# Scatter of expert rows: plain writes to a scratch table and a read-back, against an adding scatter straight into the output

## The chip, the core and the metric

One NeuronCore of a Trainium2 chip runs the kernel. The metric is the device time of one launch in microseconds (us). Engines: PE multiplies matrices, DVE and ACT do elementwise work, POOL (GpSimd) does elementwise work and issues the indirect DMAs, SP issues plain DMAs.

## The reference

The input is x, 8 x 256 tokens of 128 values (T = 2048 tokens). Two layers follow each other, each with a residual:

```python
x = x + selective_scan_layer(layernorm(x))      # state size 16, 128 channels
x = x + moe(layernorm(x))                       # 8 experts, top 2, capacity 640
# moe: softmax over 8 router logits, the best two per token, their shares renormalised;
#      each expert e takes its tokens (at most 640, those of the largest share):
#      y = (h @ w1[e].T * silu(h @ wg[e].T)) @ w2[e].T        # 128 -> 512 -> 128, float32
#      out[token] += share * y                                # up to two terms per token
```

## The kernel before, in words

Tokens lie as 16 tiles (NT) of 128 partitions by 128 values (D), in 4 chunks (NC) of 4 tiles. The scan layer runs chunk after chunk until about 180 us of the span. Its residual sum stays in SBUF as xt; the normalised rows xn of the second layer go to a DRAM table `rows` (SP, lines 419 to 424).

Then DVE chooses the two experts of each token (`choose`, `shares`), counts tokens per expert (line 711, `fullest`) and, after a branch that all engines take on that number (the search for a threshold runs only if an expert has over 640 tokens), works out for every token its slot in each expert (lines 768 to 802). For each expert e, `one_hot` and `columns` on DVE and `table(e)` on PE (line 1497, 16 matmuls of 30 columns) turn this into a table of the token numbers and shares by slot: 640 slots, 5 tiles (NQ) of 128. `gather_rows(e)` makes the row numbers gid, `scatter_rows(e)` makes the destination rows sid and the weights kw.

The experts run in order 0 to 7. For each: POOL `gather(e)` issues 5 indirect DMAs (line 1231), each of 128 rows of 512 bytes from `rows`; PE transposes them (`turn`, line 1515), multiplies (lines 1523 to 1525, up and gate), ACT and DVE form silu times up (lines 1088, 859), PE multiplies down (line 1544), ACT weighs each tile of 128 rows by kw into ye (`weigh`, line 1104; `weigh_last`, line 1114, for expert 7), and POOL `scatter(e)` issues 5 indirect DMAs (line 1241), one as soon as its tile is weighed. Written out for POOL the order is: gathers 0 to 3; scatter 0, gather 4, scatter 1, gather 5, scatter 2, gather 6, scatter 3, gather 7; scatters 4, 5, 6, 7. POOL issues in this order only. gx and ye have 4 buffers (DEEP).

The destination is a DRAM table `pairs` of 2T rows and 8 x 640 spare rows for empty slots. A token's term from its lower-numbered expert goes to row token, that from its higher one to row T + token (column 5 of the table, from lines 713 to 715), so no row is written twice and no scatter waits for another. The 2T rows are zeroed once by SP (line 412). After the scatters, `pairs` is read back into SBUF (lines 436, 439 and 1125), DVE adds both halves to xt (lines 902 and 898), and SP and ACT store xt to `out` (lines 442 and 1128).

Of the kernel before, what the change touches and what calls it, by code (L numbers as in the profile page):

```python
# [23 lines left out]
F32 = mybir.dt.float32  # L24
F32R = mybir.dt.float32r
BF16 = mybir.dt.bfloat16
# [41 lines left out]
         ("spare1", E * NQ), ("emask", NT * E)]  # L68
# [8 lines left out]
def shape_constants():  # L77

    p = np.arange(P)
    c = {  # L80
        "ident": np.eye(P),
        "ones": np.ones((P, P)),
        "tri": p[:, None] <= p[None, :],
        "blk": (p[:, None] // 16 == p[None, :] // 16) & (p[:, None] % 16 > 0),
        "iota": np.broadcast_to(p[None, :] + 1, (P, P)),
        "wred": (np.arange(P + D - GD)[None, :] == (D - GD) + p[:, None] % GD),
        "dup": p[:, None] % RANK == np.arange(RANK)[None, :],
        "selcol": p[:, None] == 16 * np.arange(E)[None, :],
        "desc": np.broadcast_to(E - np.arange(NT * E) % E, (P, NT * E)),
        "smask": np.broadcast_to(np.arange(E * NT) % NT > 0, (P, E * NT)),  # L90
        "jval": np.broadcast_to(P * (np.arange(E * NT) % NT), (P, E * NT)),
        "q5": np.broadcast_to(np.arange(NQ), (P, NQ)),
        "pval": p[:, None] + 1,
        "emask": np.broadcast_to(np.arange(NT * E) % E > 0, (P, NT * E)),
        "spare1": 2 * T + P * np.arange(E * NQ)[None, :] + p[:, None] + 1,
    }
    return np.concatenate([np.asarray(c[n], np.float32) for n, _ in CONST], axis=1)
# [9 lines left out]
def build(nc, x, wx, wdt, vectors, dskip, w1, wg, w2, consts, jbits, out, rows, pairs):  # L107
    with ExitStack() as ctx:
# [88 lines left out]
        vals = sb("vals", [P, 6, E * NT], BF16)  # L197
# [14 lines left out]
        rq = sb("rq", [P, 2, 6, NT, NQ], BF16)  # L212
        tab = sb("tab", [P, E, 6 * NQ])
        token = sb("token", [P, E, NQ])
        tk = sb("tk", [P, E, 3, NQ])
# [3 lines left out]
        GX0 = taken[0]  # L219
        gx = later(DEEP, NQ, D)  # L220
        assert DEEP * NQ >= NT
# [8 lines left out]

        back = [later(NT, D), ring[:, GX0:GX0 + NT * D].rearrange("p (j d) -> p j d", d=D)]
# [96 lines left out]
        s_scattered = [sem(f"s_scattered{b}") for b in range(DEEP)]  # L328
        s_cleared = sem("s_cleared")
        s_back = [[sem(f"s_back{k}{c}") for c in range(NC)] for k in range(2)]  # L330
        s_result = sem("s_result")
# [9 lines left out]
        outv = out.rearrange("(c j p) d -> c p j d", j=TPC, p=P)  # L341
        pairv = [pairs[k * T:(k + 1) * T, :].rearrange("(c j p) d -> c p j d", j=TPC, p=P) for k in range(2)]
# [49 lines left out]
        def _(sp):  # L392
# [6 lines left out]
            for c in range(NC):  # L399
# [3 lines left out]
                for part, ready in enumerate((s_high, s_low)):  # L403
                    sp.wait_ge(ready, 2 * c + 2)
                    rows_to = slice(64 * part, 64 * part + 64)
                    for half in range(2):
# [5 lines left out]
            nc.sync.dma_start(pairs[0:2 * T, :].rearrange("(q p) d -> p q d", p=P),  # L412
                              zero[:].rearrange("p (o d) -> p o d", o=1).to_broadcast([P, 2 * NT, D])).then_inc(s_cleared, 16)
# [5 lines left out]
            with sp.Fori(0, NC - 1) as c:  # L419
                sp.wait_ge(s_xn2, TPC * c + TPC)  # L420
                nc.sync.dma_start(rowv[c], xn[:, 0:TPC, :]).then_inc(s_rows_stored, 16)
            sp.wait_ge(s_xn2, TPC * (NC - 1) + 1)
# [10 lines left out]
            for b in range(DEEP):  # L433
                sp.wait_ge(s_scattered[b], 16 * NQ * (E // DEEP if b < DEEP - 1 else E // DEEP - 1))
            for c in range(NC):
                nc.sync.dma_start(back[0][:, TPC * c:TPC * (c + 1), :], pairv[0][c]).then_inc(s_back[0][c], 16)
            sp.wait_ge(s_scattered[DEEP - 1], 16 * NQ * (E // DEEP))
            for c in range(0, NC, 2):
                nc.sync.dma_start(back[1][:, TPC * c:TPC * (c + 1), :], pairv[1][c]).then_inc(s_back[1][c], 16)
            for c in range(0, NC, 2):  # L440
                sp.wait_ge(s_result, c + 1)
                nc.sync.dma_start(outv[c], xt[:, TPC * c:TPC * (c + 1), :]).then_inc(s_out_stored, 16)
            sp.wait_ge(s_out_stored, 16 * NC)
            sp.wait_ge(s_rows_stored, 16 * NC)

        @blk.vector
        def _(dve):
# [256 lines left out]
            def ej(a):  # L705
# [6 lines left out]

            ch.link(v.tensor_tensor_scan(rb[:, 7, :], cc("emask"), rb[:, 9, :], 0.0, ALU.mult, ALU.add))
            ch.link(v.tensor_tensor(rb[:, 8, :], rb[:, 7, :], rb[:, 9, :], ALU.subtract))
            ch.mark(v.tensor_scalar(vals[:, 5, :].rearrange("p (e j) -> p e j", j=NT), R[8].rearrange("p j e -> p e j"),
                                    float(T), None, ALU.mult))
# [92 lines left out]
            def columns(e):  # L809

                ch.link(v.tensor_tensor(q1[:, e % 2], qq[:, bass.ts(e, NT)].unsqueeze(2).to_broadcast([P, NT, NQ]),
                                        cc("q5").rearrange("p (o q) -> p o q", o=1).to_broadcast([P, NT, NQ]), ALU.is_equal))
                v.tensor_tensor(rq[:, e % 2], q1[:, e % 2].unsqueeze(1).to_broadcast([P, 6, NT, NQ]),
                                vals[:, :, bass.ts(e, NT)].unsqueeze(3).to_broadcast([P, 6, NT, NQ]),
                                ALU.mult).then_inc(s_columns, 1)

            def gather_rows(e):

                dve.wait_ge(s_table, e + 1)
                ch.link(v.tensor_copy(tab[:, e, :], psum[:, 7, 0:6 * NQ]))  # L820
                ch.link(v.tensor_tensor(token[:, e, :], tab[:, e, 0:NQ], tab[:, e, NQ:2 * NQ], ALU.add))
                v.tensor_scalar(gid[:, e, :], token[:, e, :], -1.0, 0.0, ALU.add, ALU.max).then_inc(s_gather_ids, 1)

            def scatter_rows(e):

                ch.mark(v.scalar_tensor_tensor(tk[:, e, 0, :], tab[:, e, 0:NQ], 0.0,
                                               cc("spare1")[:, e * NQ:(e + 1) * NQ], ALU.is_equal, ALU.mult))
                ch.mark(v.tensor_tensor(tk[:, e, 2, :], tab[:, e, 5 * NQ:6 * NQ], token[:, e, :], ALU.add))
                ch.link(v.tensor_tensor(tk[:, e, 1, :], tab[:, e, 2 * NQ:3 * NQ], tab[:, e, 3 * NQ:4 * NQ], ALU.add))
                v.scalar_tensor_tensor(sid[:, e, :], tk[:, e, 0, :], -1.0, tk[:, e, 2, :], ALU.add, ALU.add).then_inc(s_scatter_ids, 1)  # L830
                v.tensor_tensor(kw[:, e, :], tab[:, e, 4 * NQ:5 * NQ], tk[:, e, 1, :], ALU.add).then_inc(s_scatter_ids, 1)
# [60 lines left out]
            for k in range(2):  # L892
                for c in range(NC):
                    js = slice(TPC * c, TPC * (c + 1))
                    dve.wait_ge(s_back[k][c], 16)
                    if k:
                        ch.until(lower[c])
                        v.tensor_tensor(xt[:, js, :], xt[:, js, :], back[1][:, js, :], ALU.add).then_inc(s_result, 1)
                    else:
                        if c == 0:  # L900
                            lower = []
                        lower.append(ch.mark(v.tensor_tensor(xt[:, js, :], xt[:, js, :], back[0][:, js, :], ALU.add)))
# [3 lines left out]
        def _(act):  # L906
# [191 lines left out]
            def weigh(e, q):  # L1098
                if q == 0:
                    act.wait_ge(s_scatter_ids, 2 * e + 2)  # L1100
                    act.wait_ge(s_down, e + 1)
                    if e >= DEEP:
                        act.wait_ge(s_scattered[e % DEEP], 16 * NQ * (e // DEEP))
# [3 lines left out]
            def weigh_last(e, tiles):  # L1107

                if 0 in tiles:
                    act.wait_ge(s_scatter_ids, 2 * e + 2)  # L1110
                    act.wait_ge(s_scattered[e % DEEP], 16 * NQ * (e // DEEP))
# [11 lines left out]
            act.wait_ge(s_scattered[DEEP - 1], 16 * NQ * (E // DEEP))  # L1123
            for c in range(1, NC, 2):
                nc.scalar.dma_start(back[1][:, TPC * c:TPC * (c + 1), :], pairv[1][c]).then_inc(s_back[1][c], 16)
            for c in range(1, NC, 2):
                act.wait_ge(s_result, c + 1)
                nc.scalar.dma_start(outv[c], xt[:, TPC * c:TPC * (c + 1), :]).then_inc(s_out_stored, 16)
# [3 lines left out]
        def _(pool):  # L1132
# [102 lines left out]
            def scatter(e):  # L1235

                pool.wait_ge(s_scatter_ids, 2 * e + 2)
                for q in range(NQ):
                    pool.wait_ge(s_weighed, NQ * e + q + 1)
                    plain(pool)  # L1240
                    g.indirect_dma_start(out=pairs, out_offset=bass.IndirectOffsetOnAxis(ap=sid[:, e, q:q + 1], axis=0),  # L1241
                                         in_=ye[:, e % DEEP, q, :], in_offset=None).then_inc(s_scattered[e % DEEP], 16)

            pool.wait_ge(s_rows_stored, 16 * NC)
            pool.wait_ge(s_cleared, 16)
# [10 lines left out]
        def _(pe):  # L1256
# [233 lines left out]
            def table(e, first=False):  # L1490
# [3 lines left out]
                for j in range(NT):  # L1494
                    if first:
                        pe.wait_ge(s_first_one_hot, j + 1)
                    ins = mm(psum[:, 7, 0:6 * NQ], oh[:, e % 2, j, :], rq[:, e % 2, :, j, :], start=(j == 0),  # L1497
# [130 lines left out]
```

## Time and profile before

| what | value |
|---|---|
| median of 3 runs | 333.07 us (332.46 to 333.58) |
| the profiled execution's own time | 332.46 us |
| its span, from first to last instruction | 330.6 us |
| mean granted PE clock | 0.917 |
| PE, DVE, ACT, POOL busy | 80%, 80%, 40%, 58% of the span |
| DMA | 24.28 MB, mean 73 GB/s |

The time of a run lies 1.9 us over the span of its profile. Busy shares are means over all stages: POOL multiplies in the scan stage and only issues indirect DMAs from 204 us on, so that its work there has to be read from the timeline.

### The profile page before, as it was taken

How to read it: one execution, taken by the hardware profiler on the slowest of the kernel's cores; microseconds unless marked ns; L12 is line 12 of the kernel's file. 1: busy time of each engine (PE TensorE's matmuls, PEld its weight loads, DVE VectorE, ACT ScalarE, POOL GpSimd, SP SyncE). 2: the span in 40 equal slices, each digit the busy share in tenths (PEclk: the TensorE clock that was granted, in tenths of full speed). 3: DMA queues.
4: the chain of work that ended last, by engine and by line, in shares of the span. 5: the costliest groups of instructions: out<-in, count | busy, mean ns of one | idle time of the engine just before them, and what ended most of it. 6: DMA issues, size and time to landing. Idle time of an engine off the chain costs nothing.

```text
span 330.6 us, 4799 instructions
## 1 busy us (share of the span) xinstructions
PE 264.2 (80%) x1432; PEld 188.6 (57%) x1432; DVE 263.3 (80%) x618; ACT 131.3 (40%) x270; POOL 192.4 (58%) x152
## 2 busy tenths in 40 slices
PE   5789999649749977976697258689999999999820
PEld 3335444225326433543446136579999999999810
DVE  1699599999999999999999889684887887555333
ACT  3175796305433443343311300143553554654410
POOL 1454926599747664656572502777567777772640
PEclk9996799759998997999899659999999999999985
DMA  8005002526940001000100200224243343320168
GB/s 233 8 1 127 0 2 66 125 45 153 284 167 21 0 0 31 0 0 0 32 0 0 86 12 8 51 48 122 73 127 101 100 145 93 108 80 26 45 187 230
DMA packets 23958, 24.28 MB, mean 73 GB/s; under 512 B 2752, under 2 KB 17408, under 8 KB 23936
## 3 DMA queue, kind: packets, MB, share of 16 engines
q1 hardware_dynamic: 18752, 17.53, 18.9%
q0 software_dynamic: 2560, 5.25, 6.1%
q10 hardware_dynamic: 2624, 1.24, 1.4%
q8 instruction: 10, 0.16, 0.2%
q14 instruction: 12, 0.10, 0.1%
HBM read 13.00 MB, written 6.82 MB: 60 GB/s over the span
## 4 chain that ended last, share of the span: by engine, by line
PE 44%; DVE 24%; issue 11%; POOL 8%; ACT 5%; DMA 5%; DVEq 1%; ACTq 1%; POOLq 0%; SPq 0%
PE psum L1544 11%; DVE ring L550 6%; PE psum L1523 5%; PE psum L1525 5%; PE psum L1524 5%; POOL ring L1177 5%; DVE psum L540 4%; PE psum L1370 3%; PE psum L1332 3%; PE psum L1286 2%; DMA small<-in_small 1%; PE psum L1276 1%; POOL parts L1162 1%; PE psum L1497 1%; DMA ring<-pairs 1%
## 5 line engine op out<-in xcount | busy, mean ns | idle before, releaser
L1177 POOL TENSOR_TENSOR ring<-ring,cbc 128x1024 f32<-128x1024 f32 x31 | 73.1, 2361 | 43.7 <-DVE ring L550 42.4
L1332 PE MATMUL psum<-stack,sel_r 128*128 (+1 forms) x120 | 50.8, 522 | 25.1 <-DVE ring L550 23.1
L1370 PE MATMUL psum<-ring,cst 128*128 128x512 f32 x128 | 66.4, 647 | 0.9 <-POOL ring L1177 0.9
L550 DVE TENSOR_TENSOR_SCAN ring<-ring,psum 128x1024 f32<-128x1024 f32 x25 | 57.1, 2285 | 1.6
L1231 POOL DMA_INDIRECT ring<-rows,gid x40 | 38.8, 971 | 31.3 <-issue 24.8
L982 ACT ACTIVATE ring<-psum,nega 128x510 f32<-128x510 f32 x64 | 40.4, 680 | 36.7 <-PE psum L1332 34.8
L1332 PEld LDWEIGHTS psum<-stack,sel_r 128*128 128x128 f32 x120 | 22.1, 201 | 51.2 <-DVE ring L550 23.5
L1241 POOL DMA_INDIRECT pairs<-ring,sid x40 | 40.1, 1004 | 18.8 <-issue 15.4
L859 DVE TENSOR_TENSOR ring<-psum,ring 128x320 f32<-128x320 f32 x64 | 31.3, 491 | 21.9 <-ACT ring L1088 17.0
L1088 ACT ACTIVATE ring<-psum 128x320 f32<-128x320 f32 x64 | 27.9, 437 | 38.0 <-PE psum L1525 38.0
L1523 PE MATMUL psum<-stack 128*128 128x320 f32 x128 | 40.9, 319 | 0.5 <-ACT ring L1088 0.5
L1544 PE MATMUL psum<-w_s,ring 128*128 128x128 f32 x320 | 39.6, 277 | 1.1 <-DVE ring L859 1.1
L1370 PEld LDWEIGHTS psum<-ring,cst 128*128 128x128 f32 x128 | 25.8, 209 | 24.4 <-issue 20.2
L1524 PE MATMUL psum<-stack 128*128 128x320 f32 x128 | 39.5, 309 | 0.0
L1525 PE MATMUL psum<-stack 128*128 128x320 f32 x128 | 39.5, 309 | 0.0
L1544 PEld LDWEIGHTS psum<-w_s,ring 128*128 128x128 f32 x320 | 37.5, 192 | 1.5 <-DVE ring L859 1.3
L1304 PE MATMUL psum<-zero 128*128 128x256 bf16 x182 | 27.0, 311 | 6.4 <-DMA cst<-in_consts 3.8
L540 DVE TENSOR_TENSOR psum<-psum,bbc 128x512 f32<-128x512 f32 x50 | 31.7, 680 | 0.0
L1304 PEld LDWEIGHTS psum<-zero 128*128 128x128 bf16 x182 | 19.7, 111 | 13.1 <-issue 5.2
L807 DVE TENSOR_SCALAR ring<-iota_b,r 128x128 bf16<-128x128 bf16 x128 | 25.3, 268 | 0.0
L1523 PEld LDWEIGHTS psum<-stack 128*128 128x128 f32 x128 | 24.0, 188 | 1.2 <-issue 0.8
L1524 PEld LDWEIGHTS psum<-stack 128*128 128x128 f32 x128 | 24.1, 189 | 0.0
(187 smaller groups left out, 357.1 us busy)
## 6 DMA issues: line engine op xcount, KB each, us to landing
stack<-parts SPq DMA_DIRECT2D x16, 256.0 KB, 3.8
pairs<-zero SPq DMA_DIRECT2D x1, 2048.0 KB, 12.3
win_s<-in_wg SPq DMA_DIRECT2D x8, 256.0 KB, 3.2
win_s<-in_w SPq DMA_DIRECT2D x8, 256.0 KB, 3.9
w_s<-in_w SPq DMA_DIRECT2D x8, 256.0 KB, 2.8
ring<-pairs SPq DMA_DIRECT2D x6, 256.0 KB, 4.1
xt<-in_x SPq DMA_DIRECT2D x4, 256.0 KB, 4.4
rows<-xn SPq DMA_DIRECT2D x4, 256.0 KB, 2.3
```

What stands on the lines that cost most here:

```text
L540: v.tensor_tensor(dst, src, bbc[:, bass.ts(c, CH)], ALU.mult).then_inc(s_input, 1)
L550: v.tensor_tensor_scan(hh[:, s].rearrange("p a b -> p (a b)"), da[:, s].rearrange("p a b -> p (a b)"), inputs.rearrange("p a b -> p (a b)" ...
L982: a.activation(dst[:, :, 1:], src[:, :, 1:], ACT.Exp, scale=nega[:, g:g + 1]).then_inc(s_decay, 1)
L1177: g.tensor_tensor(hc[:, s], hh[:, s], cb, ALU.mult).then_inc(s_product, 1)
L1241: g.indirect_dma_start(out=pairs, out_offset=bass.IndirectOffsetOnAxis(ap=sid[:, e, q:q + 1], axis=0), in_=ye[:, e % DEEP, q, :], in_offse ...
L1304: mm(bank(junk, 2 * D), z[:, 0:P], z, start=True, stop=True)
L1332: ins = mm(bank(to), sel, stack[:, half, kind, bass.ts(c, CH)], start=True, stop=True)
L1370: ins = mm(bank(YB), wred[:, o:o + D], hc[:, s, k, :], start=(grp == 0), stop=(grp == NG - 1))
L1523: mm(out_, win_p[:, b, 0, k, fs], xe_p[:, b, 0, cs], start=True, stop=False)
L1524: mm(out_, win_p[:, b, 0, k, fs], xe_p[:, b, 1, cs], start=False, stop=False)
L1525: return mm(out_, win_p[:, b, 1, k, fs], xe_p[:, b, 0, cs], start=False, stop=True)
L1544: ins = mm(place, hT[:, b, f, q * P:(q + 1) * P], w2_s[:, b, f, :], start=(f == 0), stop=(f == FC - 1))
```

## The change

The scatters add into `out` instead of writing to `pairs`. `out` gets CAP = 640 spare rows behind its T rows, zeroed by SP; SP stores each chunk of xt to `out` during the scan layer; POOL waits for those stores before its first gather, and before the first scatter of each expert but the first it waits until all scatters of the experts before have landed. `pairs`, column 5 of the table and its three DVE instructions, the read-back, the eight DVE adds and the final stores are gone. The host takes the first T rows of `out`.

```diff
-        vals = sb("vals", [P, 6, E * NT], BF16)
+        vals = sb("vals", [P, 5, E * NT], BF16)
@@ sync
             sp.wait_ge(s_pool_consts, 1)
-            nc.sync.dma_start(pairs[0:2 * T, :].rearrange("(q p) d -> p q d", p=P),
-                              zero[:].rearrange("p (o d) -> p o d", o=1).to_broadcast([P, 2 * NT, D])).then_inc(s_cleared, 16)
+            nc.sync.dma_start(out[T:T + CAP, :].rearrange("(q p) d -> p q d", p=P),
+                              zero[:].rearrange("p (o d) -> p o d", o=1).to_broadcast([P, NQ, D])).then_inc(s_out_stored, 16)
...
             with sp.Fori(0, NC - 1) as c:
+                sp.wait_ge(s_x2, c + 1)
+                nc.sync.dma_start(outv[c], xt[:, bass.ts(c, TPC), :]).then_inc(s_out_stored, 16)
                 sp.wait_ge(s_xn2, TPC * c + TPC)
                 nc.sync.dma_start(rowv[c], xn[:, 0:TPC, :]).then_inc(s_rows_stored, 16)
+            sp.wait_ge(s_x2, NC)
+            nc.sync.dma_start(outv[NC - 1], xt[:, TPC * (NC - 1):, :]).then_inc(s_out_stored, 16)
...
-            for b in range(DEEP):
-                sp.wait_ge(s_scattered[b], 16 * NQ * (E // DEEP if b < DEEP - 1 else E // DEEP - 1))
-            for c in range(NC):
-                nc.sync.dma_start(back[0][:, TPC * c:TPC * (c + 1), :], pairv[0][c]).then_inc(s_back[0][c], 16)
-            sp.wait_ge(s_scattered[DEEP - 1], 16 * NQ * (E // DEEP))
-            for c in range(0, NC, 2):
-                nc.sync.dma_start(back[1][:, TPC * c:TPC * (c + 1), :], pairv[1][c]).then_inc(s_back[1][c], 16)
-            for c in range(0, NC, 2):
-                sp.wait_ge(s_result, c + 1)
-                nc.sync.dma_start(outv[c], xt[:, TPC * c:TPC * (c + 1), :]).then_inc(s_out_stored, 16)
-            sp.wait_ge(s_out_stored, 16 * NC)
+            sp.wait_ge(s_out_stored, 16 * (NC + 1))
             sp.wait_ge(s_rows_stored, 16 * NC)
+            sp.wait_ge(s_scattered, 16 * E * NQ)
@@ vector
-            ch.link(v.tensor_tensor_scan(rb[:, 7, :], cc("emask"), rb[:, 9, :], 0.0, ALU.mult, ALU.add))
-            ch.link(v.tensor_tensor(rb[:, 8, :], rb[:, 7, :], rb[:, 9, :], ALU.subtract))
-            ch.mark(v.tensor_scalar(vals[:, 5, :].rearrange("p (e j) -> p e j", j=NT), R[8].rearrange("p j e -> p e j"),
-                                    float(T), None, ALU.mult))
...
-            for k in range(2):
-                for c in range(NC):
-                    js = slice(TPC * c, TPC * (c + 1))
-                    dve.wait_ge(s_back[k][c], 16)
...
@@ scalar (weigh)
-                        act.wait_ge(s_scattered[e % DEEP], 16 * NQ * (e // DEEP))
+                        act.wait_ge(s_scattered, 16 * NQ * (e - DEEP + 1))
@@ gpsimd
                 for q in range(NQ):
                     pool.wait_ge(s_weighed, NQ * e + q + 1)
+
+                    if q == 0 and e:
+                        pool.wait_ge(s_scattered, 16 * NQ * e)
                     plain(pool)
-                    g.indirect_dma_start(out=pairs, out_offset=bass.IndirectOffsetOnAxis(ap=sid[:, e, q:q + 1], axis=0),
-                                         in_=ye[:, e % DEEP, q, :], in_offset=None).then_inc(s_scattered[e % DEEP], 16)
+                    g.indirect_dma_start(out=out, out_offset=bass.IndirectOffsetOnAxis(ap=sid[:, e, q:q + 1], axis=0),
+                                         in_=ye[:, e % DEEP, q, :], in_offset=None, compute_op=ALU.add
+                                         ).then_inc(s_scattered, 16)
 
             pool.wait_ge(s_rows_stored, 16 * NC)
-            pool.wait_ge(s_cleared, 16)
+            pool.wait_ge(s_out_stored, 16 * (NC + 1))
```

In the same way `columns` and `table` work on 5 instead of 6 columns per tile (400 instead of 480 elements, 25 instead of 30), and `scatter_rows` has one instruction less (line 828).

## Rows read from the trace of the kernel before

**Rows 1.** The page: span, and busy time of two engines.

```profile
span 330.6 us, 4799 instructions
PE 264.2 (80%) x1432; PEld 188.6 (57%) x1432; DVE 263.3 (80%) x618; ACT 131.3 (40%) x270; POOL 192.4 (58%) x152
```

**Rows 2.** Chain that ended last, 286 to 331 us: start, duration, what.

```profile
315.97 0.38 ACT ring L1114
...
317.89 2.24 DMA pairs<-ring,sid
320.14 0.36 SPq L439
320.55 4.67 DMA ring<-pairs
...
325.85 0.69 DVEq L108
```

**Rows 3.** Timeline of POOL, 284 to 320 us: start, duration, instruction, idle before.

```profile
286.68 1.00 POOL L1241 DMA_INDIRECT pairs<-ring,sid  x1 [0.30 <-issue]
...
293.50 0.96 POOL L1241 DMA_INDIRECT pairs<-ring,sid  x1 [0.31 <-ACT ring L1104]
...
305.31 0.96 POOL L1241 DMA_INDIRECT pairs<-ring,sid  x1 [5.75 <-issue]
...
310.39 0.97 POOL L1241 DMA_INDIRECT pairs<-ring,sid  x1 [0.30 <-issue]
312.57 0.97 POOL L1241 DMA_INDIRECT pairs<-ring,sid  x1 [1.21 <-ACT ring L1114]
```

**Rows 4.** Timeline of POOL, 229 to 250 us.

```profile
241.43 0.98 POOL L1231 DMA_INDIRECT ring<-rows,gid  x1 [4.51 <-DVE gid L822]
```

**Rows 5.** Timeline of DVE, 192.7 to 196 us.

```profile
193.09 0.16 DVE L711 TENSOR_REDUCE fullest<-lim 128x1 int32<-128x8 f32 x1
193.16 0.41 DVE L713 TENSOR_TENSOR_SCAN rb<-cst,rb 128x128 f32<-128x128 f32 x1
...
193.94 0.27 DVE L715 TENSOR_SCALAR vals<-rb 128x128 bf16<-128x128 f32 x1
195.17 0.42 DVE L768 TENSOR_TENSOR_SCAN rb<-cst,psum 128x128 f32<-128x128 f32 x1 [0.96 <-issue]
```

**Rows 6.** Timeline of PE, 193 to 195 us.

```profile
194.28 1.03 PE L1304 MATMUL psum<-zero 128*128 128x256 bf16 x4 [2.56 <-issue]
```

**Rows 7.** Groups of instructions by line, DVE, 182 to 204 us: count, busy, mean ns.

```profile
L813 DVE TENSOR_TENSOR rq<-q,vals 128x480 bf16<-128x480 bf16 x1 | 0.7, 657 | 0.0
```

**Rows 8.** DMA issues by line: count, KB each, us to landing.

```profile
pairs<-zero SPq DMA_DIRECT2D x1, 2048.0 KB, 12.3
...
out<-xt SPq DMA_DIRECT2D x2, 256.0 KB, 2.5
```

**Rows 9.** Timeline of all engines, 172 to 209 us: one row of DVE, one of SP.

```profile
178.44 0.17 DVE L569 TENSOR_SCALAR sm<-mv 128x4 f32<-128x4 f32 x1
...
182.18 0.38 SPq L424 DMA_DIRECT2D rows<-xn  x1
```

**Rows 10.** Lines 1241 and 1231: duration ns min/median/max; then time to landing.

```profile
L1241 POOL DMA_INDIRECT pairs<-ring,sid x40: 963/970/1379, 230.8 to 317.9; - x40
DMA to landing us min/median/max: 2.2/2.2/3.4
```

**Rows 11.** The same for the gathers of line 1231.

```profile
L1231 POOL DMA_INDIRECT ring<-rows,gid x40: 940/945/1297, 204.3 to 285.4; - x40
DMA to landing us min/median/max: 2.4/2.9/4.2
```

**Rows 12.** Timeline of PE, 299 to 302 us: the last expert's transposes.

```profile
299.40 0.71 PE L1515 MATMUL psum<-cst,ring 128*128 128x128 f32 x5
```

**Rows 13.** What writes the tensor out: line 1128, then time to landing of all four stores.

```profile
L1128 ACTq DMA_DIRECT2D out<-xt x2: 385/386/388, 324.9 to 326.6; - x2
...
DMA to landing us min/median/max: 2.4/2.6/3.7
```

More of the change, by code:

```diff
@@ L67 @@
          ("selcol", E), ("desc", NT * E), ("smask", E * NT), ("jval", E * NT), ("q5", NQ), ("pval", 1),
-         ("spare1", E * NQ), ("emask", NT * E)]
+         ("spare1", NQ)]
 COFF, _o = {}, 0
@@ L93, in shape_constants @@
         "pval": p[:, None] + 1,
-        "emask": np.broadcast_to(np.arange(NT * E) % E > 0, (P, NT * E)),
-        "spare1": 2 * T + P * np.arange(E * NQ)[None, :] + p[:, None] + 1,
+        "spare1": T + P * np.arange(NQ)[None, :] + p[:, None] + 1,
     }
@@ L104, in search_bits, with build @@
     return np.concatenate(cols, axis=1).astype(np.int32)
-def build(nc, x, wx, wdt, vectors, dskip, w1, wg, w2, consts, jbits, out, rows, pairs):
+def build(nc, x, wx, wdt, vectors, dskip, w1, wg, w2, consts, jbits, out, rows):
     with ExitStack() as ctx:
@@ L211, in build @@
         q1 = sb("q1", [P, 2, NT, NQ], BF16)
-        rq = sb("rq", [P, 2, 6, NT, NQ], BF16)
-        tab = sb("tab", [P, E, 6 * NQ])
+        rq = sb("rq", [P, 2, 5, NT, NQ], BF16)
+        tab = sb("tab", [P, E, 5 * NQ])
         token = sb("token", [P, E, NQ])
-        tk = sb("tk", [P, E, 3, NQ])
+        tk = sb("tk", [P, E, 2, NQ])
         gid = sb("gid", [P, E, NQ], I32)
@@ L218, in build @@
         kw = sb("kw", [P, E, NQ])
-        GX0 = taken[0]
         gx = later(DEEP, NQ, D)
-        assert DEEP * NQ >= NT
         stack_flat = stack[:].rearrange("p h k t -> p (h k t)")
@@ L229, in build @@
         ye = later(DEEP, NQ, D)
-        back = [later(NT, D), ring[:, GX0:GX0 + NT * D].rearrange("p (j d) -> p j d", d=D)]
         zero = sb("zero", [P, D])
@@ L327, in build @@
         s_weighed = sem("s_weighed")
[L328 to L331, printed above, removed]
+        s_scattered = sem("s_scattered")
         s_x = [sem(f"s_x_chunk{c}") for c in range(NC)]
@@ L340, in build @@
         xv = x.rearrange("(c j p) d -> c p j d", j=TPC, p=P)
-        outv = out.rearrange("(c j p) d -> c p j d", j=TPC, p=P)
-        pairv = [pairs[k * T:(k + 1) * T, :].rearrange("(c j p) d -> c p j d", j=TPC, p=P) for k in range(2)]
+        outv = out[0:T, :].rearrange("(c j p) d -> c p j d", j=TPC, p=P)
         rowv = rows.rearrange("(c j p) d -> c p j d", j=TPC, p=P)
@@ L812, in columns @@
                                         cc("q5").rearrange("p (o q) -> p o q", o=1).to_broadcast([P, NT, NQ]), ALU.is_equal))
-                v.tensor_tensor(rq[:, e % 2], q1[:, e % 2].unsqueeze(1).to_broadcast([P, 6, NT, NQ]),
-                                vals[:, :, bass.ts(e, NT)].unsqueeze(3).to_broadcast([P, 6, NT, NQ]),
+                v.tensor_tensor(rq[:, e % 2], q1[:, e % 2].unsqueeze(1).to_broadcast([P, 5, NT, NQ]),
+                                vals[:, :, bass.ts(e, NT)].unsqueeze(3).to_broadcast([P, 5, NT, NQ]),
                                 ALU.mult).then_inc(s_columns, 1)
@@ L819, in gather_rows @@
                 dve.wait_ge(s_table, e + 1)
-                ch.link(v.tensor_copy(tab[:, e, :], psum[:, 7, 0:6 * NQ]))
+                ch.link(v.tensor_copy(tab[:, e, :], psum[:, 7, 0:5 * NQ]))
                 ch.link(v.tensor_tensor(token[:, e, :], tab[:, e, 0:NQ], tab[:, e, NQ:2 * NQ], ALU.add))
@@ L824, in scatter_rows @@
             def scatter_rows(e):
-                ch.mark(v.scalar_tensor_tensor(tk[:, e, 0, :], tab[:, e, 0:NQ], 0.0,
-                                               cc("spare1")[:, e * NQ:(e + 1) * NQ], ALU.is_equal, ALU.mult))
-                ch.mark(v.tensor_tensor(tk[:, e, 2, :], tab[:, e, 5 * NQ:6 * NQ], token[:, e, :], ALU.add))
+                ch.mark(v.scalar_tensor_tensor(tk[:, e, 0, :], tab[:, e, 0:NQ], 0.0, cc("spare1"), ALU.is_equal, ALU.mult))
                 ch.link(v.tensor_tensor(tk[:, e, 1, :], tab[:, e, 2 * NQ:3 * NQ], tab[:, e, 3 * NQ:4 * NQ], ALU.add))
-                v.scalar_tensor_tensor(sid[:, e, :], tk[:, e, 0, :], -1.0, tk[:, e, 2, :], ALU.add, ALU.add).then_inc(s_scatter_ids, 1)
+                v.scalar_tensor_tensor(sid[:, e, :], tk[:, e, 0, :], -1.0, token[:, e, :], ALU.add, ALU.add).then_inc(s_scatter_ids, 1)
                 v.tensor_tensor(kw[:, e, :], tab[:, e, 4 * NQ:5 * NQ], tk[:, e, 1, :], ALU.add).then_inc(s_scatter_ids, 1)
@@ L891, in _ @@
                 expert(e, e % 2)
-            for k in range(2):
-                for c in range(NC):
-                    js = slice(TPC * c, TPC * (c + 1))
-                    dve.wait_ge(s_back[k][c], 16)
[L896 to L902, printed above, removed]
         @blk.scalar
@@ L1110, in weigh_last @@
                     act.wait_ge(s_scatter_ids, 2 * e + 2)
-                    act.wait_ge(s_scattered[e % DEEP], 16 * NQ * (e // DEEP))
+                    act.wait_ge(s_scattered, 16 * NQ * (e - DEEP + 1))
                 for q in tiles:
@@ L1122, in _ @@
             weigh_last(E - 1, range(2, NQ))
[L1123 to L1128, printed above, removed]
         @blk.gpsimd
@@ L1496, in table @@
                         pe.wait_ge(s_first_one_hot, j + 1)
-                    ins = mm(psum[:, 7, 0:6 * NQ], oh[:, e % 2, j, :], rq[:, e % 2, :, j, :], start=(j == 0),
+                    ins = mm(psum[:, 7, 0:5 * NQ], oh[:, e % 2, j, :], rq[:, e % 2, :, j, :], start=(j == 0),
                              stop=(j == NT - 1))
@@ L1620 @@
     ap = {k: nc.dram_tensor("in_" + k, a.shape, mybir.dt.from_np(a.dtype), kind="ExternalInput").ap() for k, a in arrays.items()}
-    out = nc.dram_tensor("out", [T, D], F32, kind="ExternalOutput").ap()
-    pairs = nc.dram_tensor("pairs", [2 * T + E * CAP, D], F32, kind="Internal").ap()
+    out = nc.dram_tensor("out", [T + CAP, D], F32, kind="ExternalOutput").ap()
     rows = nc.dram_tensor("rows", [T, D], F32, kind="Internal").ap()
     build(nc, ap["x"], ap["wx"], ap["wdt"], ap["small"], ap["dskip"], ap["w1"], ap["wg"], ap["w2"], ap["consts"],
-          ap["jbits"], out, rows, pairs)
+          ap["jbits"], out, rows)
     r = run_bass_kernel_spmd(nc, [{"in_" + k: a for k, a in arrays.items()}], core_ids=[0])
-    return r.results[0]["out"].reshape(BATCH, SEQ, D)
+    return r.results[0]["out"][:T].reshape(BATCH, SEQ, D)
```

## The prediction

> **What bounds the kernel now.** I read the page first, then the chain that ended last, then the timelines of the engines on it. The page [rows 1] shows PE and DVE at 80% and POOL at 58%, which alone would make POOL harmless. The chain [rows 2] shows two stages. Until 316.35 us it is the expert stage, PE with ACT's last weighing at its end; behind that comes a tail without PE: the last two scatters issued by POOL, the last one's landing (317.89 to 320.14), the second half of `pairs` read back (320.55, 4.67 us), the add, and the last store. From the landing to the end of the span that is 330.6 - 320.14 = 10.5 us, and the change removes all of it.
>
> The timeline of POOL [rows 3, 4] then shows what the busy share hid. From 241.43 us, when gather 4 begins, POOL issues one indirect DMA after another with 0.3 us between them, 20 gathers and 15 scatters (experts 1 to 3) up to 286.68 us, then scatters 4 and 5. It is idle again only for 5.75 us ahead of 305.31. So POOL is the second chain, and it has little room in exactly the instruction that the change alters.
>
> **What goes.** (1) The tail, 10.5 us, all on the path. (2) Lines 713 to 715: DVE runs them from 193.16 to 194.21 behind `fullest` (line 711, ended 193.25) and reaches line 768 at 195.17 [rows 5]. PE gets through the same branch on `fullest` at 194.28 [rows 6], 1.03 us after 193.25. DVE without the three would do about the same: 194.3 to 194.5 instead of 195.17, so I take 0.8 us (bounds 0, if the register load sets 195.17, and 1.05, their whole stretch). (3) `columns` works on 400 instead of 480 elements: 0.66 us x 80/480 = 0.1 us [rows 7], once on the path, ahead of table 0; for the other experts it, the narrower matmuls and the missing line 828 lie beside PE's work and count nothing. So gather 0 and everything behind it starts 0.9 us earlier. (4) The clearing shrinks from 2 MB, 12.3 us to landing at 80 us [rows 8], to a sixth; nothing waits for it: 0.
>
> **What is added ahead of the experts.** Four stores of 256 KB. The last can go when line 569 is done, 178.61 us, and its like takes 2.5 us to land [rows 8]: 181.1 us, before the last rows store is issued at 182.18 [rows 9] and 23 us before the first gather at 204.3 [rows 11]. The three others have a whole chunk of the scan each. The new wait ahead of the first gather costs 0; if the store delayed the rows store behind it, over 15 us would still cover it.
>
> **What the adding scatter costs.** No row of the trace shows one, and two numbers decide: x, by which POOL's instruction grows over the plain scatter's 0.97 us, and L, from its start to its landing, now 2.2 us [rows 10]. Below, x = 0, the plain scatter. Above, x = 0.945, a whole gather instruction on top [rows 11], since adding means reading 128 listed rows and writing them. The plain scatter has the writing side already and a gather is half reading, half writing; the reading half is what comes on top, so I take half a gather, x = 0.47, an issue of 1.44 us. Behind the instruction a scatter needs 2.2 - 0.97 = 1.23 us to land, a gather, which reads memory, 2.9 - 0.95 = 1.95 us. The adding scatter needs at least the 1.95 and at most both in a row, 3.18. With 0.97 + 0.47 = 1.44 us ahead that is L = 3.4 to 4.6; I take 4.0.
>
> The page "DMA: Bandwidth & Descriptors" of the Trainium skill (section "Anatomy of one DMA — SWDGE (gpsimd) path") says of the generation of descriptors: "You can emit a lot of descriptors before the incremental cost shows up"; by it x would be near 0, which is the first rival below. The trace, with 0.945 us for gathers and 0.970 for scatters, cannot tell these apart, as both have one read and one write for each row.
>
> **What the new wait costs.** Ahead of scatter e, POOL waits for the landing of scatter e - 1. For experts 1 to 4 a gather of 5 x 1.25 us (0.945 each and 0.30 between) lies between the two, longer than L: 0. Queued behind a waiting POOL are only its own later gathers and scatters. For experts 5, 6 and 7 nothing lies between: each now starts L + 0.3 us (the pause that POOL makes after each release) after the last issue of the one before.
>
> **The sum.** The 5x of scatter 0 vanish in the 4.51 us of idle time ahead of gather 4 [rows 4]. Scatters 1 to 3 add 15x ahead of scatter 4, which starts at 286.68 - 0.9 + 15x = 285.8 + 15x. Gather 7's last issue lies one step of 1.25 us ahead of that and lands 2.9 us later: with x = 0.47 at 294.5, before its transposes at 299.40 - 0.9 = 298.5 [rows 12]; so PE's own chain stays whole and expert 7 is weighed at 316.35 - 0.9 = 315.4 us. But POOL is no longer ready for it. From first to last issue a scatter takes 310.39 - 305.31 = 5.1 us [rows 3], now 5.1 + 4x. Four of them, each with its landing, and three pauses: 285.8 + 15x + 4 x (5.1 + 4x + L) + 0.9 = 307.1 + 31x + 4L. With x = 0.47 and L = 4.0: 307.1 + 14.6 + 16.0 = 337.7 us, and 0.3 us for the end (the last store before, issued at 326.6, needs up to 3.7 us, which leaves 0.3 to 330.6 [rows 13]). Span 338.0 us, against 330.6. The profiled execution took 332.46 us, 1.86 over its span: 339.9; it lies 0.6 us under the median of the runs shown, so I say **340 us**, 2.1% slower.
>
> The tail that goes gives back 10.5 us and the router 0.9; POOL takes 18.8. POOL's chain is late from the moment that its 5.75 us of slack and the 1.21 us at 312.57 are used.
>
> **The rivals.**
> A, the adding scatter is issued as cheaply as the plain one: x at most 0.1, L about 3.2. Then PE still sets scatter 6 (305.31 - 0.9 = 304.4), and only scatter 7's wait bites: with x = 0.05, last issue of 6 at 309.7, landed 312.9, scatter 7 from 313.2, its last issue 318.5, landed 321.7, span 322.0, time 323.9, median 324.5. This is the case on the other side. Its place is POOL's instruction at line 1241, and it decides from where 307.4 + 31x + 4L falls under 330.6; with L = 3.53 + x that is x = 0.26, with the lower L (2.93 + x) 0.33: an issue of 1.23 to 1.30 us instead of 0.97. For it: gather and scatter take nearly the same time though the one reads memory and the other writes it, so a part of the 0.97 is fixed. Against it: 128 more row reads must be set up by the same instruction.
> B, a whole gather on top: x = 0.945, L = 5.1: 307.4 + 29.3 + 20.4 = 357.1, time 359. Gather 7 would also come 3 us late for PE, hidden behind POOL.
> C, cheap to issue but slow to land: x = 0, L = 6: 307.4 + 24 = 331.4, time 333.3, the wait in place of the read-back and nothing gained. Against it: gathers land within 4.2 us at worst.
> D, the change brings the 10.5 + 0.9 us in full (319.2 span, 321 us) would need x = 0 and the plain L of 2.2, an addition for nothing; I see no row for it.
>
> **How the numbers follow.** The forecast (x 0.33 to 0.65) has 0.50, from 334 to 347 us. B and what lies towards it 0.13, over 347. A with D 0.29, 321 to 331. C and the strip around the break-even 0.08. This kernel's runs spread by some 0.3%, which is the bound for "same": faster 0.30, same 0.07, slower 0.63. The range reaches to 323 below, which takes in A's own number, and to 354 above, three quarters of the way to B.
>
> **What would show it.** In the changed kernel's profile: the mean of the scatter instruction (1.44 us), its landing (4.0 us), line 768 of before starting at 194.4 and the first gather at 203.4; POOL without idle time from 240.5 to the end but for waits on its own landings; scatter 4 at about 292.8 and scatter 7 at about 321 though expert 7 is weighed by 315.4; PE idle behind that. It is wrong if the instruction takes under 1.25 us (then faster), if POOL sits idle ahead of scatter 6 waiting for ACT, or if L stays near 2.2.

## The result, and the profile after

The change makes the kernel slower: 345.79 us median (345.46 to 348.39, 4 runs) against 333.2 us, a ratio of 1.0394 with a 95% interval of 1.0347 to 1.0441, or 12.6 us. The forecast was 340 us. The profiled execution took 347.88 us with a span of 345.3 us. Every ratio here and below compares executions in the faster of the two states that the chip shows, and each kernel is compared with executions of the kernel before from the same session.

The page of the changed kernel, cut to the span and the two parts that answer [rows 1]:

```profile
span 345.3 us, 4779 instructions
PE 266.5 (77%) x1432; PEld 188.7 (55%) x1432; DVE 255.4 (74%) x599; ACT 131.8 (38%) x270; POOL 215.3 (62%) x152
...
PE   5879998679689868895882496899999999994000
...
POOL 2445627699647565673744027777787887856862
```

POOL is busy for 22.9 us more, and of the engines only POOL still works in the last slices. PE's clock is not the cause. From 200 to 316 us of the span the granted clock is 1.00 in both profiles (its level of 2.4 GHz), and PE is busy for 110.6 us of that stretch before and 111.0 us after. The mean over the span is lower in the changed kernel (0.887 against 0.917) because more of the span lies behind PE's last matmul, and the granted clock of that stretch, 316 to 345 us, is 0.54, close to the lower level of 1.2 GHz. The chain that ended last, 300 to 346 us (start, duration, what), answers [rows 2]:

```profile
306.01 0.37 ACT ring L1072
306.38 0.54 issue
306.94 0.19 issue
307.13 0.36 POOL out L1206
...
314.56 3.34 DMA out<-ring,sid
318.03 0.54 issue
318.59 0.19 issue
318.78 0.36 POOL out L1206
...
326.21 3.41 DMA out<-ring,sid
```

From here on the chain is POOL's: issues, a landing, a pause, issues. The first row, an ACT instruction, is a wrong turn of the view, as shown below. Line 1206 is the adding scatter. Its instructions and their landings, which answer [rows 10]:

```profile
L1206 POOL DMA_INDIRECT out<-ring,sid x40: 1552/1554/1804, 230.9 to 337.9; - x40
...
DMA to landing us min/median/max: 3.2/3.4/5.0
```

So x = 1.554 - 0.970 = 0.58 us (forecast 0.47) and L = 3.4 us (forecast 4.0). The timeline of POOL, with the rows that answer [rows 3, 4]:

```profile
241.41 1.02 POOL L1193 DMA_INDIRECT ring<-rows,gid  x1 [1.45 <-DVE gid L803]
...
295.38 1.62 POOL L1206 DMA_INDIRECT out<-ring,sid  x1 [0.30 <-issue]
...
302.91 1.55 POOL L1206 DMA_INDIRECT out<-ring,sid  x1 [0.31 <-issue]
307.13 1.55 POOL L1206 DMA_INDIRECT out<-ring,sid  x1 [2.67 <-ACT ring L1072]
...
314.56 1.55 POOL L1206 DMA_INDIRECT out<-ring,sid  x1 [0.30 <-issue]
318.78 1.55 POOL L1206 DMA_INDIRECT out<-ring,sid  x1 [2.66 <-DMA out<-ring,sid]
...
330.50 1.55 POOL L1206 DMA_INDIRECT out<-ring,sid  x1 [2.74 <-DMA out<-ring,sid]
...
337.93 1.56 POOL L1206 DMA_INDIRECT out<-ring,sid  x1 [0.30 <-issue]
```

The first issues of scatters 4 to 7 stand at 295.38, 307.13, 318.78 and 330.50: about 11.7 us for each expert. The profile puts the wait ahead of 307.13 down to ACT, whose instruction ended at 306.38. That instruction weighs a tile of expert 6, though, and scatter 5 needs one of expert 5, which ACT had weighed by 292.4:

```profile
292.02 0.36 ACT L1072 ACTIVATE ring<-psum,kw 128x128 f32<-128x128 f32 x1
```

The other thing that scatter 5 waits for is the landing of scatter 4, whose last issue stands at 302.91: 302.91 + 3.4 = 306.3, and with the same 0.8 to 0.9 us behind it as at the two later waits that is 307.1. So POOL's chain runs unbroken from scatter 1 on, and the 5.75 us of idle time ahead of scatter 6 are gone.

The prediction did not foresee one thing: the last scatter is issued at 337.93 and has landed by 341.3, and the span ends at 345.3. The line with which all engines finish (line 107 there, 108 before), in the changed kernel:

```profile
L107 POOLq DRAIN  x1: 12183/12183/12183, 332.9 to 332.9; - x1
L107 SPq COMPARE_BRANCH  x1: 38/38/38, 341.4 to 341.4; - x1
...
L107 SPq EVENT_SEMAPHORE  x1: 17/17/17, 345.2 to 345.2; - x1
```

and in the kernel before:

```profile
L108 POOLq DRAIN  x1: 8572/8572/8572, 316.9 to 316.9; - x1
...
L108 SPq COMPARE_BRANCH  x1: 43/43/43, 330.3 to 330.3; - x1
```

SP has seen all landings at 341.4 and then waits 3.7 us for POOL, whose drain runs to 332.9 + 12.2 = 345.1, 5.6 us past the end of its last issue (339.5). The profile lets the drain start while POOL still issues scatters, so only its end is read here. In the kernel before it ran to 316.9 + 8.6 = 325.5, 6.6 us past its last issue's end (318.9), under the tail of read-back, adds and stores, which ended at 330.3. What the change took off the end uncovered it.

### The profile page after: what moved, and what is told of

The parts are those of the page before. It is cut to its first block, busy times and chain, and to the rows that moved or that the text cites. A ratio compares the mean times of both kernels' runs of the same rounds, so it can differ in the third digit from the quotient of the medians.

```text
span 345.3 us, 4779 instructions
## 1 busy us (share of the span) xinstructions
PE 266.5 (77%) x1432; PEld 188.7 (55%) x1432; DVE 255.4 (74%) x599; ACT 131.8 (38%) x270; POOL 215.3 (62%) x152
## 3 DMA queue, kind: packets, MB, share of 16 engines
q0 software_dynamic: 7040, 5.25, 12.3%
## 4 chain that ended last, share of the span: by engine, by line
PE 35%; DVE 24%; issue 17%; POOL 12%; DMA 4%; ACT 4%; POOLq 1%; DVEq 1%; ACTq 0%
PE psum L1510 9%; DVE psum L526 6%; DVE ring L536 5%; PE psum L1489 5%; PE psum L1491 5%; PE psum L1490 5%; POOL ring L1139 5%; POOL out L1206 4%; DMA out<-ring,sid 2%; PE psum L1298 2%; PE psum L1270 2%; POOL parts L1124 1%; PE psum L1463 1%; DMA small<-in_small 1%; DVE sm L559 1%
## 5 line engine op out<-in xcount | busy, mean ns | idle before, releaser
L1206 POOL DMA_INDIRECT out<-ring,sid x40 | 63.0, 1575 | 19.3 <-issue 11.0
L1298 PE MATMUL psum<-stack,sel_r 128*128 (+1 forms) x120 | 52.2, 532 | 23.2 <-DVE ring L536 20.9
L1336 PE MATMUL psum<-ring,cst 128*128 128x512 f32 x128 | 67.2, 650 | 1.9 <-POOL ring L1139 1.4
```

The costliest lines, as they stand in the source:

```text
L1206: g.indirect_dma_start(out=out, out_offset=bass.IndirectOffsetOnAxis(ap=sid[:, e, q:q + 1], axis=0), in_=ye[:, e % DEEP, q, :], in_offset= ...
L1298: ins = mm(bank(to), sel, stack[:, half, kind, bass.ts(c, CH)], start=True, stop=True)
L1336: ins = mm(bank(YB), wred[:, o:o + D], hc[:, s, k, :], start=(grp == 0), stop=(grp == NG - 1))
```

## The experiments

The theory: the loss is POOL's chain, made of 35 longer instructions (scatters 1 to 7) and, because they make POOL late, of three landings; the end is set by POOL's drain. The rivals: the new wait between experts is the cost by itself; the end is the last landing.

**1. The adding scatter alone, in the kernel before.**

```diff
-            nc.sync.dma_start(pairs[0:2 * T, :].rearrange("(q p) d -> p q d", p=P),
-                              zero[:].rearrange("p (o d) -> p o d", o=1).to_broadcast([P, 2 * NT, D])).then_inc(s_cleared, 16)
+            nc.sync.dma_start(pairs.rearrange("(q p) d -> p q d", p=P),
+                              zero[:].rearrange("p (o d) -> p o d", o=1).to_broadcast([P, 2 * NT + E * NQ, D])).then_inc(s_cleared, 16)
...
-                                         in_=ye[:, e % DEEP, q, :], in_offset=None).then_inc(s_scattered[e % DEEP], 16)
+                                         in_=ye[:, e % DEEP, q, :], in_offset=None, compute_op=ALU.add
+                                         ).then_inc(s_scattered[e % DEEP], 16)
```

> The kernel before with the adding scatter alone: it adds into the scratch table (all of it zeroed first), without the wait between experts and with the read-back. Theory (POOL's instruction is what costs: 1.55 us instead of 0.97, x = 0.58): scatters 1 to 3 put off scatter 4 by 15 x 0.58 = 8.7 us to 295.4, twenty issues of 1.86 us follow back to back, last one at 330.6, landed 3.4 us later at 334.0, and the tail of 10.5 us behind it: span about 344.5, time 346, 4% over the kernel before. Rival (the new wait between experts is what costs, POOL has room for longer instructions): within 1% of 333.

Measured: 347.74 us, ratio 1.0431 (1.037 to 1.0492), span 345.4. The chain that ended last, 326 to 346 us:

```profile
329.83 1.55 POOL pairs L1241
331.38 0.30 issue
331.69 3.22 DMA pairs<-ring,sid
334.91 0.02 issue
334.93 0.36 SPq L439
335.29 0.04 issue
335.34 4.67 DMA ring<-pairs
```

The last issue comes at 331.69 instead of 317.89 [rows 2], 13.8 us later, with no wait added. The larger zeroing is no part of this: the first scatter stands at 230.8 us as in the kernel before [rows 10]. The addition alone makes the kernel slower by some 4%; that POOL had room for it is refuted.

**2. The wait alone, in the kernel before.**

```diff
                     pool.wait_ge(s_weighed, NQ * e + q + 1)
+                    if q == 0 and e:
+                        pool.wait_ge(s_scattered[(e - 1) % DEEP], 16 * NQ * ((e - 1) // DEEP + 1))
                     plain(pool)
```

> The kernel before with the wait between experts alone, scatters plain: scatter 5 starts after 292.2 + 2.2 + 0.9 = 295.3 and is done long before scatter 6 (305.3, set by ACT); scatter 7 starts at 310.4 + 2.2 + 0.9 = 313.5 instead of 312.6. Theory: 0.7 to 0.9 us more, +0.2 to 0.3%, time 333.9. Rival (the wait is the main cost): 5 us or more.

Measured: 333.35 us, ratio 1.002 (0.9982 to 1.0057). The interval holds both no change and the 0.7 to 0.9 us expected, and leaves out 5 us. The timeline of its POOL shows the wait at work:

```profile
290.75 0.97 POOL L1243 DMA_INDIRECT pairs<-ring,sid  x1 [0.31 <-issue]
293.86 0.97 POOL L1243 DMA_INDIRECT pairs<-ring,sid  x1 [2.14 <-ACT ring L1104]
...
303.84 0.97 POOL L1243 DMA_INDIRECT pairs<-ring,sid  x1 [3.90 <-ACT ring L1104]
...
308.94 0.97 POOL L1243 DMA_INDIRECT pairs<-ring,sid  x1 [0.30 <-issue]
312.05 0.97 POOL L1243 DMA_INDIRECT pairs<-ring,sid  x1 [2.14 <-DMA pairs<-ring,sid]
```

Scatter 5 is held up by 1.8 us and the idle time ahead of scatter 6 shrinks from 5.75 to 3.90 us: paid out of slack. Scatter 7 waits 2.14 instead of 1.21 us.

**3. Both, in the kernel before** (the edits of 1 and 2).

> The kernel before with both: the adding scatter into the zeroed scratch table and the wait between experts. Theory: POOL-bound from scatter 4 at 295.4, each following expert 4 x 1.86 + 3.4 + 0.9 = 11.7 us, last landing about 341.3, tail of 10.5 behind it: span 352, time 354, 6% over. So wait and addition together cost more than both alone (+13 and +1), since the landing shows only when POOL is late. Rival (costs simply add up): 347.

Measured: 354.2 us, ratio 1.0606 (1.0547 to 1.0664), span 353.4, last issue at 339.82. With the addition the wait costs 1.75 points more (6.06 against 4.31%, some 6 us), without it 0.2. In the trace POOL sits idle for 2.52, 2.63 and 2.55 us ahead of scatters 5 to 7, where it paused 0.30 us without the wait, 6.8 us in all: a wait that slack paid for is on the path once POOL is late. The rival "costs simply add up" (347) is out. From here to the changed kernel (1.0394) the gain of the removed tail is 2.1 points, 7 us, and not the 10.5 that the tail is long.

**4. The changed kernel with a plain scatter.**

```diff
-                                         in_=ye[:, e % DEEP, q, :], in_offset=None, compute_op=ALU.add
+                                         in_=ye[:, e % DEEP, q, :], in_offset=None
```

> The changed kernel with a plain scatter to the same rows of out, so the addition is left out; waits kept. Theory (addition = the loss, and the end is set by POOL's drain some 5.8 us after its last issue, not by the landing): last issue at about 318.6, ended 319.6, drain to 325.4; span 325.5, time 327.5, 1.7% faster than before. Rival (the end is the last landing plus 0.3): last landing 320.8, span 321, time 323.

Measured: 327.55 us, ratio 0.9809 (0.9753 to 0.9864), span 327.0. This kernel leaves out the sum, as later rows overwrite earlier ones, so it is a measurement and no replacement. Its scatter instruction and its finishing line:

```profile
L1206 POOL DMA_INDIRECT out<-ring,sid x40: 965/969/1377, 231.2 to 319.1; - x40
...
L107 POOLq DRAIN  x1: 9320/9320/9320, 317.4 to 317.4; - x1
L107 SPq COMPARE_BRANCH  x1: 38/38/38, 321.5 to 321.5; - x1
```

All has landed at 321.5, the drain ends at 326.7, 6.6 us past the last issue's end (320.1). So everything in the change but the addition makes the kernel 1.9% faster (1.4 to 2.5), with the uncovered drain already in it; the addition costs the rest, 18 us between the two medians.

**5. More work at the end, under the drain.**

```diff
             sp.wait_ge(s_scattered, 16 * E * NQ)
+            nc.sync.dma_start(xt[:, 0:TPC, :], outv[0]).then_inc(s_late_read, 16)
+            sp.wait_ge(s_late_read, 16)
```

> The changed kernel, and SP reads 256 KB of out back into SBUF after the last scatter has landed and waits for it, 3 to 4 us of added work at the very end. Theory (the end is POOL's drain, which runs on until 5.6 us after its last issue, 3.8 us after the last landing): nothing or at most 0.5 us more than the changed kernel, which took 345.8. Rival (the last landing sets the end and the rest is an epilogue): the full 3 to 4 us more.

Measured: 346.86 us, ratio 1.0408 (1.0336 to 1.0481) against 1.0394 for the changed kernel: 0.5 us more, within both intervals, where 3 to 4 us would be 1%. One SP row of its timeline, and its finishing line:

```profile
340.62 0.41 SPq L432 DMA_DIRECT2D xt<-out  x1
```

```profile
L107 POOLq DRAIN  x1: 12185/12185/12185, 332.1 to 332.1; - x1
L107 SPq COMPARE_BRANCH  x1: 38/38/38, 343.5 to 343.5; - x1
```

The read is issued at 340.62 and done by 343.5; the drain ends at 344.3. Some 2.9 us of work at the very end are free, in the trace as in the times.

**6. What the price of an addition hangs on.** Five kernels scatter less, so that their instruction and landing can be read, from one execution each: half the rows or a quarter, adding or plain, and half the columns. They leave out the rest of the rows or columns.

```diff
-ap=sid[:, e, q:q + 1], axis=0), in_=ye[:, e % DEEP, q, :]
+ap=sid[0:64, e, q:q + 1], axis=0), in_=ye[0:64, e % DEEP, q, :]       # half; [0:32] for a quarter
```

> The changed kernel scatters only rows 0 to 63 of each tile (half of the rows are left out). Theory (the instruction's time is by row, x = 0.58 us for 128 rows or 4.5 ns each): 1.55 us falls to between 0.78 (all of it by row) and 1.26 (only x by row). Rival (an addition has a fixed price per instruction): stays at 1.5 or above.

> The kernel before scatters only rows 0 to 63 of each tile, plain (the other half is left out). With 64 rows the adding instruction took 1.40 instead of 1.55 us, so 0.15 us for 64 rows. Theory (an addition has a fixed price and a small one by row; plain rows cost about half of an adding row): plain falls from 0.97 by 0.04 to 0.10 us, to 0.87 to 0.93. Rival (rows cost the same in both, all of x is fixed): 0.82. Its span is that of before within 1 us, as the tail is unchanged.

> The changed kernel scatters only rows 0 to 31 of each tile (three quarters are left out). A line through 1.55 us at 128 rows and 1.40 at 64 gives 1.32 us at 32 rows. Theory (fixed price plus a price by row): 1.30 to 1.34. Rival (the price comes in steps, by engine or packet): 1.40 or under 1.25.

> The kernel before scatters only rows 0 to 31 of each tile, plain (three quarters are left out). Theory: on a line with 0.97 us at 128 rows, 0.85 to 0.92, and the distance to the adding one of 32 rows, the fixed part of x, is 0.4 us or more of the 0.58. Rival (x is by row): the distance falls to a quarter, 0.15 us.

For half the columns:

```diff
-out=out, ... in_=ye[:, e % DEEP, q, :]
+out=narrow, ... in_=ye[:, e % DEEP, q, 0:D // 2]        # narrow: a DRAM table of 64 columns, zeroed by SP at the start
```

> The changed kernel adds only 64 of the 128 columns of each row, 256 bytes instead of 512, into a narrower scratch table (the other half is left out). Theory (by row, not by byte): the instruction stays at 1.55 us, its landing shortens by a few tenths at most. Rival (by byte): 1.2 us or less.

| rows of 512 bytes | adding, us (median) | plain, us | difference x | landing, adding / plain |
|---|---|---|---|---|
| 128 | 1.554 | 0.970 | 0.58 | 3.4 / 2.2 |
| 64 | 1.401 | 0.897 | 0.50 | 3.0 / 2.1 |
| 32 | 1.302 | 0.868 | 0.43 | 2.6 (one row) / 2.0 |
| 128 of 256 bytes | 1.554 | | | 3.2 / |

The same line for the two kernels of 64 rows, adding and plain:

```profile
L1206 POOL DMA_INDIRECT out<-ring,sid x40: 1392/1401/1822, 227.9 to 329.7; - x40
```

```profile
L1241 POOL DMA_INDIRECT pairs<-ring,sid x40: 892/897/1268, 232.2 to 319.4; - x40
```

And for 32 rows, adding, with the landing as its chain shows it, and plain:

```profile
L1206 POOL DMA_INDIRECT out<-ring,sid x40: 1301/1302/1807, 229.4 to 328.0; - x40
...
318.06 2.63 DMA out<-ring,sid
...
L1241 POOL DMA_INDIRECT pairs<-ring,sid x40: 859/868/1131, 232.1 to 319.2; - x40
```

Rows of 256 or 512 bytes take the same instruction time. My expectation for half the rows missed: I had looked for 0.78 to 1.26 us and found 1.40. Lines through 32 and 128 rows, adding and plain, leave x = 0.38 us at no rows at all, and 0.20 us come from the 128 rows. So by this estimate, which reaches beyond the 32 rows measured, two thirds of what an addition adds are a price per instruction. The expectations for the other three kernels with fewer rows, written after that miss, held for the instruction; the span of the plain one with 64 rows, 332.2 us, lies 1.6 us above the kernel before's where 1 us was expected.

**7. A shorter tail for the kernel before:** the second read-back, the adds and the stores in 8 pieces instead of 4 (FINE = 8, TPF = NT // FINE = 2 tiles each; `pairf` and `outf` are the views of `pairs` and `out` in such pieces, and ACT's loops over the odd pieces change alike).

```diff
-            for c in range(0, NC, 2):
-                nc.sync.dma_start(back[1][:, TPC * c:TPC * (c + 1), :], pairv[1][c]).then_inc(s_back[1][c], 16)
+            for c in range(0, FINE, 2):
+                nc.sync.dma_start(back[1][:, TPF * c:TPF * (c + 1), :], pairf[c]).then_inc(s_back[1][c], 16)
...
-                nc.sync.dma_start(outv[c], xt[:, TPC * c:TPC * (c + 1), :]).then_inc(s_out_stored, 16)
+                nc.sync.dma_start(outf[c], xt[:, TPF * c:TPF * (c + 1), :]).then_inc(s_out_stored, 16)
```

> The kernel before with the last part of its tail in 8 pieces instead of 4 (read-back of the second half of the scratch table, add, store). The last add handles 2 tiles instead of 4 (0.35 instead of 0.69 us) and the last store 128 KB; against it twice as many issues of 0.4 to 0.5 us per queue. Theory: 0.3 to 0.8 us less, 332.5 us. Rival (transfers of the 1 MB set it, issues get in the way): no gain or 0.5 us more.

Measured: ratio 1.0005 (0.9957 to 1.0054). The times show no gain, but the interval, 1.6 us to either side, cannot rule out the 0.3 to 0.8 us expected, and in the one profile the stretch from the last landing (318.2) to the end (327.8) is 9.6 instead of 10.5 us. Whether it helps stays open. Of the kernels run here only that of experiment 4 is faster than the kernel before, and it leaves out the sum.

## Why the prediction was right or wrong, step by step

- **The mechanism held up to the last landing, and failed behind it.** POOL is the second chain, a longer scatter uses up its 5.75 us, and from scatter 4 on POOL sets the end. Expert 7 is weighed by 316.4 us (forecast 315.4), and PE's own chain stays whole: its last transposes stand at 299.6 us (forecast 298.5).
- **x, the instruction: 0.58, forecast 0.47.** Half a gather came near for a wrong reason. The reading half of a gather was thought of as work by row; by the estimate of experiment 6 two thirds of x do not depend on rows. From gather 4 to the first issue of scatter 4 it is 295.38 - 241.41 = 54.0 us instead of 52.3, +1.7 us.
- **L, the landing: 3.4, forecast 4.0** (bounds 3.4 to 4.6, at x = 0.47). Less its instruction it is 1.85 us, next to a gather's 1.66 in the same profile (landing 2.6) and 1.95 in the one before, and far from the 3.18 of both in a row. Four times 0.6: -2.4 us.
- **The pause behind a wait: 0.9, forecast 0.3.** From last issue to next first issue it is 318.78 - 314.56 = 4.22 us, 3.34 of them to the landing. The chain shows the rest as pieces of "issue" of 0.54 and 0.19 us. The 0.3 us in the timeline is the pause between instructions that had nothing to wait for. Three times 0.6: +1.7 us; the longer instructions within scatters 4 to 7 add 1.9.
- **The end: 4.0 us behind the last landing, forecast 0.3.** This is the step that failed. The prediction took over the 0.3 us that stood behind the last store of the kernel before and did not ask what else ended there; POOL's drain was in the trace of before, ending at 325.5 us, 5 us ahead of the end, hidden by the tail that the change removes. Experiment 5 shows that it is the drain and not an epilogue behind the landing. +3.7 us, the largest single miss.
- **The router: forecast 0.9 us earlier.** From the end of `fullest` to the scan behind the branch:

```profile
193.97 0.16 DVE L697 TENSOR_REDUCE fullest<-lim 128x1 int32<-128x8 f32 x1
195.40 0.42 DVE L749 TENSOR_TENSOR_SCAN rb<-cst,psum 128x128 f32<-128x128 f32 x1 [1.26 <-issue]
```

  That is 1.27 us instead of the 1.92 of [rows 5], so 0.65 was gained (0.8 forecast), and `columns` took 0.57 instead of 0.66 us. But this profile reached `fullest` 0.9 us later than the one of before, the first gather starts at 204.5 us (forecast 203.4), and gather 4 at 241.41 as before: +0.9 against the sum. The scan stage was already 0.9 us behind at 67 us of the span, ahead of every instruction that the change touches, and over the profiles of all kernels here the first gather lies anywhere from 201.5 to 205.7 us. This is how far two profiles differ before anything was changed, and part of what a sum against one of them cannot hit.
- **The sum:** 338.0 + 1.7 - 2.4 + 1.7 + 1.9 + 3.7 + 0.9 = 345.5, against a span of 345.3. The timed median, 345.8 us, is 5.8 above the 340 forecast, less than the 7.3 us between the spans because the profiled execution, at 347.88 us, lies above the median. Part of the agreement is luck: the landing was put 2.4 us too long, against 9.9 us of misses the other way.
- **One slip within the prediction.** "Scatter 7 at about 321" does not follow from its own sum, which gives 292.8 + 3 x (5.1 + 4 x 0.47 + 4.0) + 0.9 = 326.7; measured were 330.50. The time was worked out without it.
- **Rival A** (cheap to issue) would have had its time: experiment 4, with x = 0, took 327.55 us, against 324.5 in the prediction, which left out the drain. Its condition, x at most 0.1, did not come about. The Trainium skill ("DMA: Bandwidth & Descriptors", section "Anatomy of one DMA — SWDGE (gpsimd) path") says that many descriptors can be emitted before their cost shows, by which x would be near 0. The trace agrees for plain rows, where 96 more cost 0.10 us, and not for the addition, which costs 0.58 us. **B** (x = 0.945) put x 0.36 us too high, and **C** (slow landing) did not occur: L was 3.4, not 6.
- **The crossing** at an instruction of 1.23 to 1.30 us left out the drain (3.7 us) and the longer pauses (1.7). With these, and with the landing 1.85 us behind the instruction, which makes L = 2.82 + x, the prediction's 307.4 + 31x + 4L becomes 324.1 + 35x and falls under 330.6 at x = 0.19. So the crossing lies near 1.16 us, an estimate that no run tried.

## What to carry to other kernels

An engine's mean busy share (58%) says nothing of its room in the stage that a change lengthens: read its timeline there, count its idle time, and set the number of instructions times the growth against it. A wait that costs next to nothing while the waiting engine has slack (here 0.2%, within the noise) costs nearly its full length once that engine is late (6 us for three), so price a new wait and a longer instruction together. When a change cuts off a tail, list all that ended under the tail, the closing drain of each engine too: the latest of these is the new end.

## What the runs showed of the hardware

- An adding indirect DMA of 128 rows keeps POOL for 1.55 us instead of 0.97, and also for 1.55 us when its rows have 256 bytes instead of 512. It lands 3.4 us after its start instead of 2.2.
- It also moves in smaller packets. Of the queue of the indirect DMAs the pages say, changed kernel and then the one with 64 adding rows:

```profile
q0 software_dynamic: 7040, 5.25, 12.3%
```

```profile
q0 software_dynamic: 4480, 3.94, 8.8%
```

  The kernel before has 2560 packets for its 80 indirect DMAs, 32 each, and still 2560 with 64 or 32 plain rows. With 32 for each of 40 gathers the adding scatters have (7040 - 1280) / 40 = 144 packets, 80 with 64 rows and, by 3200 in all, 48 with 32 rows: one for each row and 16 more.
- POOL pauses 0.30 us between two indirect DMAs that wait for nothing, and issues again 0.9 us after a landing that it really waited for (318.78 - 314.56 - 3.34).
- POOL's closing drain ends 5.5 to 5.6 us past the end of the last adding scatter of 128 rows (the changed kernel and experiments 1, 3, 5 and half the columns) and 6.6 to 6.7 us past the end of the last one in all other kernels here, plain ones of any length and adding ones of 64 or 32 rows. Why it takes this long, and why the two values differ, was not tried.
